# A transformer block's hand-over from attention to feed-forward written out: LayerNorm 2 of batches 5 to 7 moved ahead, output copies moved to VectorE, up products moved behind the last score tiles

## The diff under test

Slots 8 and 9 leave the loop and are written out for each engine. GpSimd runs `norm2` of batches 4 and 5 one behind the other in slot 8, and of batch 6 before slot 10; `x_scales` and `quantise_x` of batches 4 and 5 come before slot 10, those of batches 6 and 7 in slots 10 and 11 (before: 5, 6 and 7 in slots 10, 11 and 12). The places of the `xq` transposes from slot 10 on stay. The output copies of batches 6 and 7 go from ScalarE to VectorE, those of batch 7 around `hidden(0)`. The first `up` product comes behind the last `scores_b`; the last weight unit's transposes come ahead of `scores_b(7, 0)`.

```diff
-    BIAS_AT = {5: 0, 6: 1, 7: 2, 8: 3, 9: 4, 13: 5, 14: 6, 15: 7}
+    BIAS_AT = {5: 0, 6: 1, 7: 2, 12: 4, 13: 5, 14: 6, 15: 7}
+    XS_AT = {10: 6, 11: 7}
...
-        w_at = {(3, 6): 0, (4, 6): 1, (5, 6): 2, (6, 6): 3, (7, 6): 4, (8, 6): 5}
+        w_at = {(3, 6): 0, (4, 6): 1, (5, 6): 2, (6, 6): 3, (7, 6): 4, (8, 4): 5}
...
 # GpSimd: the loop now ends at slot 7, then
+            for i in range(2):
+                quantise_x(3, i)
+            for i in range(2):
+                attend(5, i)
+            for b in (4, 5):
+                for i in range(3):
+                    norm2(b, i)
+            for b in (4, 5):
+                for i in range(2):
+                    quantise_x(b, i)
+            for i in range(2):
+                attend(6, i)
+            add_bias(3)
+            for i in range(3):
+                norm2(6, i)
+            for i in range(2):
+                attend(7, i)
+
+            for k in range(UP + 1, SLOTS):
+                t = k - UP - 1
+                if t < B - 1:
+                    quantise_hidden(t, 0)
+                    quantise_hidden(t, 1)
+                if k in XS_AT:
+                    for i in range(2):
+                        quantise_x(XS_AT[k], i)
+                if k == UP + 1:
+                    for i in range(3):
+                        norm2(7, i)
+                if k in BIAS_AT:
+                    add_bias(BIAS_AT[k])
...
 # ScalarE: outputs_in(b) and outputs_out(b) are the two copies, called in the loop up to slot 7, then
+            exps(B - 2, 4)
+            evacuate(("max", B - 1))
+            exps(B - 2, 5)
+            outputs_out(B - 3)
+            evacuate(("xq", 2))
+            exps(B - 2, 6)
+            exps(B - 2, 7)
+            for q in range(KV):
+                exps(B - 1, q)
+            silu(0)
+            evacuate(("xq", 3))
+            silu(1)
...
 # VectorE
+            def outputs_in(b):
+
+                dve.wait_ge(pv_full, 2 * b + 2)
+                nc.vector.tensor_copy(oT[:, b % 2, :], ps[:, 6, :]).then_inc(oT_done, 1)
+
+            def outputs_out(b):
+                dve.wait_ge(o_full, b + 1)
+                dve.wait_ge(att_done, b - 1)
+                nc.vector.tensor_copy(o_nat[:, b % 2],
+                                      ps[:, 6, :].rearrange("s (g v c) -> s g v c", g=G, v=KV)[:, :, :, 0:V1]).then_inc(o_done, 1)
...
+            for i in range(4):
+                x_scales(3, i)
+            denominators(5)
+            for i in range(4, 7):
+                x_scales(3, i)
+            stats2_of(4, 0)
+            x_scales(3, 7)
+            stats2_of(4, 1)
+            stats2_of(5, 0)
+            stats2_of(5, 1)
+            move_weights(WUNITS - 1)
+            outputs_in(6)
+            for i in range(8):
+                x_scales(4, i)
+            for i in range(4):
+                x_scales(5, i)
+            outputs_out(6)
+            denominators(6)
+            for i in range(4, 8):
+                x_scales(5, i)
+            stats2_of(6, 0)
+            stats2_of(6, 1)
+            outputs_in(7)
+            hidden(0)
+            h_max(0)
+            outputs_out(7)
+            denominators(7)
...
 # TensorE
+            scores_b(B - 2, 4)
+            turn_of(("max", B - 1))
+            scores_b(B - 2, 5)
+            outputs(B - 3)
+            turn_of(("xq", 2))
+            scores_b(B - 2, 6)
+            scores_b(B - 2, 7)
+            values(B - 2, 0)
+            turn_of(("w", WUNITS - 1))
+            scores_b(B - 1, 0)
+            scores_b(B - 1, 1)
+            values(B - 2, 1)
+            scores_b(B - 1, 2)
+            scores_b(B - 1, 3)
+            turn_of(("xq", 3))
+            scores_b(B - 1, 4)
+            scores_b(B - 1, 5)
+            outputs(B - 2)
+            scores_b(B - 1, 6)
+            scores_b(B - 1, 7)
+            up(0, 0)
+            up(0, 1)
+            values(B - 1, 0)
+            up(1, 0)
+            up(1, 1)
+            values(B - 1, 1)
+            up(2, 0)
+            outputs(B - 1)
+            up(2, 1)
...
```

More of the change, by code:

```diff
@@ L470, in _ @@
             norm1_scales(2, 1)
-            for k in range(SLOTS):
+            for k in range(B):
                 group = {0: 3, 3: 4}.get(k)
-                t = k - UP - 1
                 x_b = x_batch(k - 5)
-                if 0 <= t < B - 1:
-                    quantise_hidden(t, 0)
-                    quantise_hidden(t, 1)
                 if k + 2 < B:
@@ L493, in _ @@
                         split_k_rest(i)
-                if 3 <= k < B + 3:
+                if 3 <= k:
                     attend(k - 3, 0)
@@ L589, in _ @@
             value_tiles()
-            for k in range(SLOTS):
+            def outputs_in(b):
+                act.wait_ge(pv_full, 2 * b + 2)
+                nc.scalar.activation(oT[:, b % 2, :], ps[:, 6, :], ACT.Copy).then_inc(oT_done, 1)
+            def outputs_out(b):
+                act.wait_ge(o_full, b + 1)
+                if b >= 2:
+                    act.wait_ge(att_done, b - 1)
+                    act.wait_ge(den_done, b - 1)
+                nc.scalar.activation(o_nat[:, b % 2],
+                                     ps[:, 6, :].rearrange("s (g v c) -> s g v c", g=G, v=KV)[:, :, :, 0:V1],
+                                     ACT.Copy).then_inc(o_done, 1)
+            for k in range(B):
                 for p in range(PAIRS):
@@ L604, in _ @@
                         gated_bias()
-                    if k == UP and p % 2 == 1 or UP < k < UP + B and p % 2 == 0 and (k, p) != (UP + B - 1, 2):
+                    if k >= 2 and p == 3:
+                        outputs_in(k - 2)
+                    if k >= 3 and p == 0:
+                        outputs_out(k - 3)
+            exps(B - 2, 4)
[10 more added lines that the diff above has]
+            silu(1)
+            for k in range(UP + 1, SLOTS):
+                for p in range(PAIRS):
+                    for u in (2 * p, 2 * p + 1):
+                        if turns[k][u]:
+                            evacuate(turns[k][u])
+                    if k < UP + B and p % 2 == 0 and (k, p) != (UP + B - 1, 2):
                         silu(2 * (k - UP) + p // 2)
@@ L608, in _ @@
                         silu(2 * B - 1)
[L609 to L621, removed]
                     t = k - DOWN
@@ L865, in weights_step, with outputs_in, outputs_out @@
                         weight_scale(turn[1])
-            for k in range(SLOTS):
+            def outputs_in(b):
+                dve.wait_ge(pv_full, 2 * b + 2)
+                nc.vector.tensor_copy(oT[:, b % 2, :], ps[:, 6, :]).then_inc(oT_done, 1)
+            def outputs_out(b):
+                dve.wait_ge(o_full, b + 1)
+                dve.wait_ge(att_done, b - 1)
+                nc.vector.tensor_copy(o_nat[:, b % 2],
+                                      ps[:, 6, :].rearrange("s (g v c) -> s g v c", g=G, v=KV)[:, :, :, 0:V1]).then_inc(o_done, 1)
+            for k in range(B):
                 pair = {0: 2, 2: 3}.get(k)
-                t = k - UP
                 x_b = x_batch(k - 5)
[L871 to L881, removed]
+                row_max(k, 0)
                 if k == 0:
@@ L889, in _ @@
                     nc.vector.tensor_scalar(s_out[:], w_gam[:, 1, 2:3], g_tanh[:, 1:2], 1.0 / 127.0, ALU.mult, ALU.mult).then_inc(so_done, 1)
[L890 to L899, removed]
+                for i in range(4):
+                    x_scales(x_b, i)
+                row_max(k, 1)
                 weights_step(k, 1)
-                if 3 <= k < B + 3:
+                if 3 <= k:
                     denominators(k - 3)
-                if t == 1:
-                    hidden(2)
                 if 1 <= k and k + 1 < B:
@@ L911, in _ @@
                 x_scales(x_b, 5)
-                if k < B:
-                    row_max(k, 2)
+                row_max(k, 2)
                 weights_step(k, 2)
@@ L924, in _ @@
                     stats1_of(2 * pair + 1, 1)
[L925 to L933, removed]
                 if turns[k][6] and turns[k][6][0] == "w":
                     move_weights(turns[k][6][1])
-                if k < B:
-                    row_max(k, 3)
+                row_max(k, 3)
                 weights_step(k, 3)
-                if k < B:
-                    split_max(k, 0)
-                    split_max(k, 1)
+                split_max(k, 0)
+                split_max(k, 1)
                 if k == 0:
@@ L947, in _ @@
                 weights_step(k, 4)
+            for i in range(4):
[12 more added lines that the diff above has]
+                x_scales(4, i)
+            for i in range(4):
+                x_scales(5, i)
[10 more added lines that the diff above has]
+            denominators(7)
+            for k in range(UP + 1, SLOTS):
+                t = k - UP
+                x_b = XS_AT.get(k)
+                if t <= B:
+                    hidden(2 * t - 1)
+                    h_scales(t - 1, 1)
```

(48 more changed lines are left out.)

## What the kernel has to compute

```python
def bit_linear(x, w, b):
    gamma_x = clip(max(abs(x), axis=-1), 1e-05)
    x_dq = clip(round(x * 127 / gamma_x), -128, 127) * gamma_x / 127
    gamma_w = clip(mean(abs(w)), 1e-05)
    w_dq = clip(round(w / gamma_w), -1, 1) * gamma_w
    return x_dq @ w_dq.T + b

x = x + tanh(g_xattn[0]) * attention(layernorm(x), ctx, ctx)     # softmax over 128 keys
h = layernorm(x)
x = x + tanh(g_ffn[0]) * bit_linear(silu(bit_linear(h, gate_w, gate_b)) * bit_linear(h, val_w, val_b), out_w, out_b)
```

## Where the time went without the edit

| what | value |
|---|---|
| median of 3 runs | 141.64 us (141.61 to 141.87) |
| the profiled execution | 141.7 us, its span 139.9 us |
| PE busy | 119.2 us (85%) |
| VectorE (DVE) busy | 110.3 us (79%) |
| GpSimd (POOL) busy | 99.2 us (71%) |
| ScalarE (ACT) busy | 88.5 us (63%) |

### One profiled run, no edit

How to read it: one execution, slowest core, us unless ns; L and a number is a source line. 1 busy time by engine, 2 the same in 40 slices (tenths; PEclk the granted TensorE clock), 3 DMA queues, 4 the chain that set the end, 5 groups by cost and what they waited for, 6 DMA issues and landing times. The chain is left out here.

```text
span 139.9 us, 3207 instructions
## 1 busy us (share of the span) xinstructions
PE 119.2 (85%) x1073; PEld 67.7 (48%) x1073; DVE 110.3 (79%) x270; ACT 88.5 (63%) x166; POOL 99.2 (71%) x172
## 2 busy tenths in 40 slices
PE   4958797999998999699989988989599939997571
PEld 4956785764563655346634543413233425444350
DVE  6988888769679789789999974249959796999951
ACT  3067309999798877577867787797152617556240
POOL 7338899889969959896669888381968586477500
PEclk9999789999999999999999999999956999999777
DMA  5589700000000000000000000000000101111012
GB/s 119 125 348 424 294 10 5 5 7 0 2 9 2 5 5 0 5 5 2 3 0 9 6 3 2 2 5 2 0 2 0 37 0 37 42 37 40 0 40 77
DMA packets 5242, 6.01 MB, mean 43 GB/s; under 512 B 2538, under 2 KB 4714, under 8 KB 4970
## 3 DMA queue, kind: packets, MB, share of 16 engines
q1 hardware_dynamic: 4186, 5.54, 11.4%
q10 hardware_dynamic: 1040, 0.26, 0.8%
HBM read 4.60 MB, written 1.05 MB: 40 GB/s over the span
## 5 line engine op out<-in xcount | busy, mean ns | idle before, releaser
L713 DVE TENSOR_REDUCE neg_max<-ps 128x8 f32<-128x1024 f32 x32 | 38.8, 1216 | 7.5 <-PE ps L1046 7.3
L547 ACT ACTIVATE probs<-ps 128x512 f32<-128x512 f32 x64 | 35.6, 600 | 4.1 <-PE ps L1058 3.0
L1136 PE MATMUL ps<-ones 128*128 128x128 f32 x120 | 19.8, 311 | 2.1 <-POOL ident_b L301 2.1
L1096 PE MATMUL ps<-gvT,xqT 128*128 128x512 bf16 x64 | 19.1, 403 | 1.5 <-DVE w_sb L809 1.0
L1058 PE MATMUL ps<-q_stack,k_stack 50*128 50x512 bf16 x64 | 17.6, 384 | 2.2 <-DMA q_stack<-max_T 1.5
L1136 PEld LDWEIGHTS ps<-ones 128*128 128x128 f32 x120 | 16.6, 212 | 4.7 <-POOL ident_b L301 2.1
L1075 PE MATMUL ps<-probs,v_tiles 128*32 128x512 f32 x128 | 17.0, 604 | 0.1
L425 POOL TENSOR_SCALAR w_sb<-w_sb,hgam 128x1024 f32<-128x1024 f32 x7 | 7.8, 1121 | 10.6 <-DVE hgam L833 9.0
L628 ACT ACTIVATE hqT<-ps 128x512 bf16<-128x512 bf16 x16 | 8.7, 594 | 10.5 <-PE ps L1113 10.5
L1046 PE MATMUL ps<-k_stack,q_stack 48*128 48x128 bf16 x256 | 13.0, 221 | 1.9 <-DVE neg_max L713 1.0
L1046 PEld LDWEIGHTS ps<-k_stack,q_stack 48*128 48x128 bf16 x256 | 7.9, 95 | 13.9 <-issue 13.0
(11 more groups left out here) (118 smaller groups left out, 232.5 us busy)
## 6 DMA issues: line engine op xcount, KB each, us to landing
w_sb<-in_L_ffn_gate_w SPq DMA_DIRECT2D x1, 1024.0 KB, 9.0
w_sb<-in_L_ffn_val_w SPq DMA_DIRECT2D x1, 1024.0 KB, 12.1
w_sb<-in_L_ffn_out_w SPq DMA_DIRECT2D x1, 1024.0 KB, 12.3
out<-y SPq DMA_DIRECT2D x8, 128.0 KB, 1.7
x_sb<-in_x SPq DMA_DIRECT2D x1, 512.0 KB, 10.0
ctx_sb<-in_ctx ACTq DMA_DIRECT2D x1, 256.0 KB, 3.9
x_sb<-in_x SPq DMA_DIRECT2D x2, 128.0 KB, 3.2
x_sb<-in_x SPq DMA_DIRECT2D x1, 256.0 KB, 4.0
```

Of the source, the lines that this page charges most:

```text
L547: nc.scalar.activation(probs[:, n % PRING, :], ps[:, 4 + n % 2, :], ACT.Exp, scale=SCALE).then_inc(exp_done, 1)
L713: nc.vector.tensor_reduce(neg_max[:, b % 2, :].rearrange("s (e pg) -> s e pg", e=2)[:, :, p * G:(p + 1) * G], ps[:, at:at + 2, :].rearrang ...
L1096: nc.tensor.matmul(ps[:, bank, :], xqT[:, t, c, :], gvT[:, which, c, half * HB:(half + 1) * HB, :], start=(c == 0), stop=False)
L1136: nc.tensor.matmul(ps[:, bank, 0:P], ones[:], ones[:], start=True, stop=True)
```

## Measured

The kernel now needs 2.9% less time.

| | before | after |
|---|---|---|
| median | 141.62 us | 137.06 us |
| span of the profiled execution | 139.9 us | 134.7 us |
| VectorE busy share | 79% | 84% |
| ScalarE busy share | 63% | 64% |

The ratio is 0.9706, 95% interval 0.9616 to 0.9795: about 4.2 us less by the means (2.9 to 5.4). Executions of one and the same kernel lie up to 2.5% apart here, the slower ones mostly at a lower mean granted clock of TensorE.

A forecast was written before the change was run, and what follows sets the result against it. No engine was taken as full in slots 8 to 13; a ring of waits between VectorE and GpSimd set the pace. -3.8 -1.2 +1.4 +0.9 = -2.7 us gave 138.9 us, range 136.9 to 141.1.

The forecast's parts named there:

- a ring: Slots 8 to 13: VectorE waits for GpSimd's normalised tile, queued behind rounding that waits for scales VectorE forms afterwards.
- three waits, 3.8 us, go: VectorE's waits of 1.66, 0.99 and 1.14 us between hidden(1) and hidden(9) should go, 3.8 us less.
- one batch of scales leaves slots 10 to 13, 1.2 us: On VectorE, one batch of LayerNorm 2 scales leaves these slots, estimated to save 1.2 us for all eight operations.
- hidden(1) 1.4 us later: Batch 7's copies on VectorE ahead of hidden(0) and hidden(1), the first waiting for value products: 1.4 us more.
- 0.9 us given back to the low clock: After the thin hand-over TensorE's low clock was expected again, slow up products taking back about 0.9 us.
- Slots 14 on kept their pace: From slot 14 on the pace was forecast to stay unchanged.
- The feared other side: VectorE's longer queue delays hidden(0) 3 us or more, low clock into slots 12 and 13: 142.5 us; slower 0.13.

## Review

### Why the prediction was right

The forecast was 138.9 us (136.9 to 141.1) for a kernel that took 141.64 us; it takes 137.06 us, ratio 0.9706 (0.9616 to 0.9795), which is 0.2 us above the lower end of that range. In what follows hidden(n) is VectorE's product for the n-th half batch, hidden(1) opening slot 10 and hidden(9) slot 14; the common point is TensorE's transpose of the last row maxima at the start of slot 8; dummy products are products that nobody reads, put into TensorE's idle gaps in the first slot and in the tail.

**Main cause, shown.** GpSimd finishes batches 5 to 7 earlier (the first residual of batch 7, LayerNorm 2 and rounding), and VectorE their scales. In the kernel before, VectorE waited 1.66 and 0.99 us for normalised tiles that stood in GpSimd's queue behind the rounding of a hidden tile, which itself waits for scales that VectorE forms behind its wait of the slot before: a ring, as forecast. With only these places put back into the changed kernel, the waits were 1.65 and 1.05 us again, the stretch from the common point to hidden(9) grew by 4.93 us and the time rose from 137.19 to 141.86 us (both with dummy products). With the earlier work on GpSimd but without the moved copies and up products it was 137.56 us, against 139.91 us for the kernel before, all with these dummies. The lag costs more than the whole change gains (4.93 against 3.37 us in that stretch), which fits that the change also makes hidden(1) 1.4 us late.

The ring has lost a lap and is not gone. Batch 7's normalised tile still stands behind the rounding of the first hidden tile, and VectorE still waits 0.24 us for it. VectorE's wait in slot 11 shrank from 1.66 us because the first residual of batch 7 (`attend(7)`, 1.45 us of GpSimd's queue) no longer stands between the two: from the end of that rounding to the end of the normalised tile it was 4.21 us before and is 2.79 us after. The forecast did not name this step; that it accounts for the wait is read from the rows, as no run moves it alone.

**Term: three waits, 3.8 us, go.** Somewhat too large: 0.24 us for a normalised tile and 0.32 us for a gate remain, so about 3.2 us went. Another wait of 0.28 us for a gate is not there in the execution that stayed at full clock in these slots, and counts with the clock below.

**Term: one batch of scales leaves slots 10 to 13, 1.2 us.** About right by the rows, not isolated by a run. In the kernel before, the scales of a hidden tile together with a batch of these scales took VectorE 2.28 us (110.50 to 112.78), and alone 0.82 us (115.68 to 116.50): 1.46 us.

**Term: hidden(1) 1.4 us later.** Right in size, and for the reason given, but with one operation left out. From the common point to hidden(1) it became 1.42 us longer (13.63 to 15.05). In the rows of the kernel after, the two gates were ready at 90.90 and 92.24 us, and the products that need them started at 93.19 and 95.26 us: hidden(0) behind the first copy, which waited 1.06 us for the value products (0.68 us later than before), hidden(1) another 0.74 us behind the second copy and the reciprocal of batch 7's denominators. The forecast did not count that reciprocal. It matters: with copies and up products undone hidden(0) came 1.1 us earlier, but hidden(1) still at 14.81 us, because the reciprocal in front of it waited 1.26 us for the copy on ScalarE; with the reciprocal moved behind hidden(1) as well, it came at 13.21 us.

**Term: 0.9 us given back to the low clock.** Too large, and its reasoning was off. The forecast expected the low clock of the kernel before to return and to cost. It read a mean of 0.59 over 100 to 104 us as the lower level for half of the time; by stretches of 1 us it was about 3.3 of these 4 us, and 6.8 us in all (100.7 to 107.6 us). That low clock cost nothing: with TensorE's gaps filled there, hidden(1) to hidden(5) took 12.03 us at full clock and 12.02 at the low one, because VectorE's waits set the pace. After the change the low clock was there for about 3.4 us in one execution and not at all in another, and hidden(1) to hidden(9) took 18.95 and 18.42 us: about 0.5 us.

**The sum.** As measured, -3.2 -1.5 +1.4 +0.5 makes -2.8 us, and slots 8 to 13 gave 2.88 us in the two profiled executions, where -3.8 -1.2 +1.4 +0.9 = -2.7 was forecast. The mechanism was right; that the sum agrees to 0.2 us is luck in part, for the errors of 0.6, 0.3 and 0.4 us in its terms cancel. Slots 14 on kept their pace, as forecast: from hidden(9) to the end the kernel after took 20.5 us, and so did the kernel before where the tail ran at full clock. The feared other side, hidden(0) 3 us or more later, did not come: it was 0.68 us.

The spans differ by 5.2 us, because the execution before also had the low clock in front (0.6 to 1.2 us of the 1.22 us there) and in the tail (0.50 at 132 to 134 us, 1.1 us), and the execution after in neither. With dummy products in both kernels front and tail ran at full clock, and the medians were 2.7 us apart (139.91 and 137.19 us), the stretch up to hidden(9) 3.4 us; the changed kernel then had a low stretch at 57 to 61 us in the profiled execution, which the other had not. So the excess of the measured difference over the forecast is, as far as the traces show it, the place where the low clock fell. Whether the change makes a low stretch in front or tail less likely stays open; its instructions in front are the same.

Not tried: the copies, the up products and the earlier weight unit each by itself. Copies and up products together changed 137.56 into 137.19 us, less than the intervals can tell.

### What to carry to other kernels

Where engines work through fixed queues, look for a ring: an engine waits for a tile that stands in another's queue behind work which itself waits for the first. Moving the late tile ahead of that work, or other work out from between the two, shortens it; here an engine that was 79% busy lost over 3 us to such a ring. When queues are rewritten, see what a short operation with a late input stands in front of: with the copies on ScalarE, moving a 0.35 us reciprocal behind a ready product let that product start 1.6 us earlier, of which 0.8 us were left four slots on. And where executions differ by the place of the clock, compare distances from one instruction that both traces have.

### What the runs showed of the hardware

What a low clock costs depended on which engine set the pace. Beside VectorE's waits 6.8 us of it cost 0.0 us. At 102.5 to 105.9 us of the kernel after 3.4 us of it cost 0.5 us: two waits of 0.17 and 0.28 us for TensorE's results followed it, which the execution at full clock there does not have. In the tail of the kernel before 3.4 us of it cost 1.1 us; there eight transposes took 1.04 us instead of 0.62 and eight down products 1.86 instead of 1.03 to 1.05 us. At 57 to 61 us, where TensorE was busy throughout, two executions had about 3.4 us of it and reached the common point at 82.2 us, where those with a front at full clock reached it at 80.2 to 80.8 us.

The place of the low clock is not the program's alone: of six kernels with the same dummies and the same instructions up to slot 7, two had that stretch at 57 to 61 us and four had not. With TensorE's idle gaps of slots 10 to 13 filled, the low stretch lay at 109 to 113 us instead of 100.7 to 107.6 us, and the time was the same (ratio 1.0013); one execution cannot tell whether the filling moved it. Of twelve executions of the kernel before taken together, four with a mean granted clock of 0.994 to 0.996 took 139.72 to 139.99 us, and four with 0.958 or 0.959 took 141.59 to 142.82 us. The Trainium skill, page "TensorE: Matmul & The Clock Gate", Part 1, says that the clock gate's trace events, in the three kernels measured there, show two values only, half and full, and that the moment of the change varies from run to run. The rows agree: stretches of 1 us lie at 0.50 or 1.00 but for those where the clock changes, and kernels with the same instructions had their low stretches at different places.
